# A CIN tower on one core: loads reordered, folds in two-dimensional blocks, longer feature instructions

### What is the reference?

```python
e = jnp.stack([tbl_f[ids[:, f]] for f in range(26)], axis=1)        # 512 x 26 x 32
x1 = jnp.einsum('bik,bjk,hij->bhk', e, e, W1) + b1[None, :, None]   # 128 maps
x2 = jnp.einsum('bik,bjk,hij->bhk', x1, e, W2) + b2[None, :, None]  # 128 maps
z = jnp.sum(jnp.concatenate([x1, x2], axis=1), axis=-1)             # 512 x 256
h = jnp.concatenate([z, dense_ctx], axis=1)                         # 512 x 272
h = jnp.maximum(h @ W_top1 + b_top1, 0.0)                           # 512 wide
h = jnp.maximum(h @ W_top2 + b_top2, 0.0)                           # 256 wide
y = h @ W_top3                                                      # 512 x 1
```

### Which lines change?

The tables are loaded in two parts each, 112 and 13 of their 125 partitions. w1 is loaded next, then the dense input, then the dense rows of `W_top1` and `b_top1`, which now come whole into a room beside the dense copy and are set into `wt1d` by four copies of ScalarE. The two bias loads stay behind w2, and what VectorE makes of the biases comes after the choice 2. The folds are found as two-dimensional blocks; the additions into `coef` signal fewer times; the feature and diag instructions, of 8 samples' columns each before, are of up to 32.

```diff
@@ -124,12 +124,14 @@
         bias_z = sb("bias_z", [P, 2])
 
         dense_in = sb("dense_in", [P, TILES, DENSE])
-        dense_sb = stack[:, :, :, :].rearrange("p l c r -> p (l c r)")[:, 0:TILES * P].rearrange(
-            "p (t m d) -> p t m d", t=TILES, m=MID1)
+
+        sums_room = stack[:, :, :, :].rearrange("p l c r -> p (l c r)")
+        dense_sb = sums_room[:, 0:TILES * P].rearrange("p (t m d) -> p t m d", t=TILES, m=MID1)
         denseT = sb("denseT", [P, TILES, P])
         dense_h = sb("dense_h", [P, MID1, TILES, P])
         wt1 = sb("wt1", [P, 2, TOP1])
         wt1d = sb("wt1d", [P, P])
+        wt1d_in = sums_room[0:DENSE + 1, TILES * P:TILES * P + TOP1]
         wt2 = sb("wt2", [P, MID1, TOP2])
         wt3 = sb("wt3", [P, MID2])
         bt2 = sb("bt2", [P, MID2])
...
-        folds = []
...
-        fold_runs = {}
-        for d, s, i, d2, i2, l2 in folds:
-            src, dst = ((i + s) % C, d * C + i), (l2, d2 * C + i2)
-            runs = fold_runs.setdefault((d2, (l2 - i2) % C), {}).setdefault((d, s), [])
-            if runs:
-                s0, t0, n = runs[-1]
-                if src == (s0[0] + n, s0[1] + n) and dst == (t0[0] + n, t0[1] + n):
-                    runs[-1] = (s0, t0, n + 1)
-                    continue
-            runs.append((src, dst, 1))
+        def fold_blocks():
+            def names(d, i, l):
...
+            left = {l * CW + r: names(*divmod(r, C), l) for r in range(HALF, PAIRS) for l in range(C)}
+            fits = lambda x, y: x in left and y in left[x]
+            blocks = []
...
+            return blocks
...
         fold_rounds = []
-        for by_source in fold_runs.values():
-            for n, runs in enumerate(by_source.values()):
-                if n == len(fold_rounds):
-                    fold_rounds.append([])
-                fold_rounds[n] += runs
+        met = []
+        for _, x, y, (ex, ey, k), (dx, dy, n) in fold_blocks():
+            cells = {y + a * ey + j * dy for a in range(k) for j in range(n)}
+            at = max([m + 1 for m, seen in enumerate(met) if seen & cells], default=0)
+            if at == len(fold_rounds):
+                fold_rounds.append([])
+                met.append(set())
+            fold_rounds[at].append((x, y, [ex, k], [ey, k], [dx, n], [dy, n]))
+            met[at] |= cells
         FOLDS = 1 + len(fold_rounds)
@@ -317,18 +351,18 @@
         def _(sp):
             sp.dma_start(ids_sb[:, :, :], ids.bitcast(U32).rearrange("(t p) f -> p t f", p=P)).then_inc(s_ids, 16)
             with nc.allow_non_contiguous_dma(reason="a few hundred biases"):
-                for j, f in enumerate(HOT):
-                    sp.dma_start(tab[0:TP, j, :], tables[f].rearrange("(p w) k -> p (w k)", p=TP)).then_inc(s_tab, 16)
+
+                for p0, p1 in ((0, TP // 16 * 16), (TP // 16 * 16, TP)):
+                    for j, f in enumerate(HOT):
+                        rows = tables[f].rearrange("(p w) k -> p (w k)", p=TP)
+                        sp.dma_start(tab[p0:p1, j, :], rows[p0:p1]).then_inc(s_tab, 16)
+                sp.dma_start(w1_sb[:, :, :], w1).then_inc(s_w1, 16)
                 sp.dma_start(dense_in[:, :, :], dense_ctx.rearrange("(t p) f -> p t f", p=P)).then_inc(s_dense, 16)
-                for m in range(MID1):
-                    sp.dma_start(wt1d[m * K:m * K + DENSE, :],
-                                 w_top1[2 * P:2 * P + DENSE, m * P:(m + 1) * P]).then_inc(s_wt1d, 16)
-                    sp.dma_start(wt1d[m * K + DENSE:m * K + DENSE + 1, :],
-                                 b_top1[m * P:(m + 1) * P].rearrange("(a n) -> a n", a=1)).then_inc(s_wt1d, 16)
+                sp.dma_start(wt1d_in[0:DENSE, :], w_top1[2 * P:2 * P + DENSE, :]).then_inc(s_dense, 16)
+                sp.dma_start(wt1d_in[DENSE:DENSE + 1, :], b_top1.rearrange("(a n) -> a n", a=1)).then_inc(s_dense, 16)
                 sp.dma_start(w2_nat, w2).then_inc(s_w2, 16)
-                sp.dma_start(w1_sb[:, :, :], w1).then_inc(s_w1, 16)
-                sp.dma_start(bias_in[:, 0:1], b1.rearrange("(p a) -> p a", a=1)).then_inc(s_w1, 16)
-                sp.dma_start(bias_in[:, 1:2], b2.rearrange("(p a) -> p a", a=1)).then_inc(s_w1, 16)
+                sp.dma_start(bias_in[:, 0:1], b1.rearrange("(p a) -> p a", a=1)).then_inc(s_bias, 16)
+                sp.dma_start(bias_in[:, 1:2], b2.rearrange("(p a) -> p a", a=1)).then_inc(s_bias, 16)
                 sp.dma_start(wt1[:, :, :], w_top1[0:2 * P, :].rearrange("(c p) n -> p c n", p=P)).then_inc(s_top, 16)
                 sp.dma_start(wt2[:, :, :], w_top2.rearrange("(c p) n -> p c n", p=P)).then_inc(s_top, 16)
                 sp.dma_start(wt3[:, :], w_top3.rearrange("(c p) a -> p (c a)", p=P)).then_inc(s_top, 16)
@@ -450,9 +484,12 @@
                 act.wait_ge(s_lo_pe, j + 1)
                 nc.scalar.copy(low[:, j, :], early_ps[j][:, :]).then_inc(s_low, 1)
             act.wait_ge(s_ones, 1)
-            act.wait_ge(s_dense, 16)
+            act.wait_ge(s_dense, 48)
             nc.scalar.copy(dense_sb[:, :, :, 0:DENSE],
                            dense_in[:, :, :].unsqueeze(2).to_broadcast([P, TILES, MID1, DENSE])).then_inc(s_spread, 1)
+            for m in range(MID1):
+                last = nc.scalar.copy(wt1d[m * K:m * K + DENSE + 1, :], wt1d_in[:, m * P:(m + 1) * P])
+            last.then_inc(s_wt1d, 1)
             act.wait_ge(s_dense_pe, 1)
 
             nc.scalar.copy(denseT[:, :, :].rearrange("d t (b q) -> d t q b", q=QUADS),
@@ -478,7 +515,7 @@
             for t in range(TILES):
                 if t == 1:
                     copy_turned(LATE, len(turn_banks))
-                    act.wait_ge(s_w1s, 1)
+                    act.wait_ge(s_bias_z, 1)
                     act.wait_ge(s_top, 64)
                 if t >= 1:
                     copy_z(t - 1, 0)
@@ -558,8 +595,7 @@
                                                ALU.is_equal, ALU.mult).then_inc(s_chosen, 1)
 
             choose(0)
-            dve.wait_ge(s_w1, 48)
-            nc.vector.tensor_scalar(bias_z[:, :], bias_in[:, :], float(K), None, ALU.mult).then_inc(s_w1s, 1)
+            dve.wait_ge(s_w1, 16)
             whole = w1_sb[:, :, :].rearrange("m i j -> m (i j)")
             clique_step = C * (FIELDS + 1)
@@ -578,22 +614,24 @@
                         nc.vector.tensor_copy(dst, diagonal(i0, j0, i1 - i0))
                     else:
                         nc.vector.tensor_tensor(dst, diagonal(i0, j0, i1 - i0), diagonal(j0, i0, i1 - i0), ALU.add)
-            nc.vector.tensor_copy(w1s[:, 2 * PAIRS:CW], bias_in[:, 0:1]).then_inc(s_w1s, 1)
             choose(1)
             for c in range(2):
                 x = slice(c * C, (c + 1) * C)
                 y = slice((1 - c) * C, (2 - c) * C)
                 nc.vector.tensor_tensor(cross[:, c, WRAP:WRAP + C, :], w1_sb[:, x, y],
                                         w1_sb[:, y, x].rearrange("m j i -> m i j"), ALU.add).then_inc(s_w1s, 1)
-            dve.wait_ge(s_w1s, 4)
+            dve.wait_ge(s_w1s, 2)
             for c in range(2):
                 nc.vector.tensor_copy(cross[:, c, 0:WRAP, :], cross[:, c, C:C + WRAP, :])
                 nc.vector.tensor_copy(cross[:, c, WRAP + C:EXT, :], cross[:, c, WRAP:2 * WRAP, :]).then_inc(s_w1s, 1)
             choose(2)
-            dve.wait_ge(s_w1s, 6)
+            dve.wait_ge(s_w1s, 4)
             dve.wait_ge(s_clear, 1)
             nc.vector.tensor_copy(cross_l[:, 0:C, 0:C],
                                   cross[:, 0, WRAP:WRAP + C, :].rearrange("m i l -> m l i")).then_inc(s_w1s, 1)
+            dve.wait_ge(s_bias, 32)
+            nc.vector.tensor_scalar(bias_z[:, :], bias_in[:, :], float(K), None, ALU.mult).then_inc(s_bias_z, 1)
+            nc.vector.tensor_copy(w1s[:, 2 * PAIRS:CW], bias_in[:, 0:1]).then_inc(s_w1s, 1)
             choose(3)
 
@@ -635,26 +673,26 @@
                 nc.vector.tensor_copy(feat[:, t % 2, c, :, ROWS:ROWS + WRAP],
                                       fields[:, 0:WRAP, :].rearrange("p f b -> p b f")).then_inc(s_wrap, 1)
 
-            def diag_of(t, c, g):
-
-                bs = slice(g * CHUNK, (g + 1) * CHUNK)
+            def diag_of(t, c, g0, g1):
+
+                bs = slice(g0 * CHUNK, g1 * CHUNK)
                 nc.vector.tensor_tensor(
                     diag[:, t % 2, bs, COL[c]:COL[c] + C, :],
-                    fields[:, :, bs].rearrange("p f b -> p b f").unsqueeze(3).to_broadcast([P, CHUNK, C, QUADS]),
-                    mask[:, :].unsqueeze(1).unsqueeze(1).to_broadcast([P, CHUNK, C, QUADS]),
-                    ALU.mult).then_inc(s_diag[c], 1)
-
-            def products_of(t, c, g):
-
-                if g == 0:
+                    fields[:, :, bs].rearrange("p f b -> p b f").unsqueeze(3).to_broadcast([P, (g1 - g0) * CHUNK, C, QUADS]),
+                    mask[:, :].unsqueeze(1).unsqueeze(1).to_broadcast([P, (g1 - g0) * CHUNK, C, QUADS]),
+                    ALU.mult).then_inc(s_diag[c], g1 - g0)
+
```

(129 more changed lines are left out.)

### What does the profiler show before the change?

How to read it: one execution, slowest core, us unless ns; L and a number is a source line. 1 busy time by engine, 2 the same in 40 slices (tenths; PEclk the granted TensorE clock), 3 DMA queues, 4 the chain that set the end, 5 groups by cost and what they waited for, 6 DMA issues and landing times.

```text
span 158.3 us, 3351 instructions
## 1 busy us (share of the span) xinstructions
PE 148.9 (94%) x1300; PEld 139.1 (88%) x1300; DVE 90.5 (57%) x281; ACT 79.4 (50%) x172; POOL 85.0 (54%) x95
## 2 busy tenths in 40 slices
PE   6799499999799999989999999999999999999984
PEld 5742279999699999989999999999999999999982
DVE  5950935978988999999790890169088010000020
ACT  7535058963437992412669501547930345791032
POOL 4777877777777777777777777777600000000000
DMA  2889400000000100100000100000000000000000
GB/s 47 178 347 303 119 19 12 14 15 21 12 12 12 17 15 14 19 13 12 12 17 14 19 13 12 12 17 14 15 4 2 0 4 0 0 0 4 2 0 1
DMA packets 6466, 5.40 MB, mean 34 GB/s; under 512 B 3449, under 2 KB 5937, under 8 KB 6322
## 3 DMA queue, kind: packets, MB, share of 16 engines
q1 hardware_dynamic: 3634, 3.74, 7.5%
q0 software_dynamic: 2816, 1.45, 5.2%
HBM read 5.18 MB, written 0.00 MB: 33 GB/s over the span
## 4 chain that ended last, share of the span: by engine, by line
PE 82%; DMA 5%; DVE 5%; SPq 4%; issue 2%; ACT 1%; DVEq 0%
PE ring_ps L883 31%; PE z_ps L913 25%; DMA bias_in<-in_L_rec_b_dram 5%; PE ring_ps L803 5%; PE h_ps L970 4%; PE h_ps L984 3%; PE h_ps L816 2%; PE h_ps L860 2%; DVE diag L641 1%; DVE coef L724 1%; PE ring_ps L984 1%; PE z_ps L816 1%; PE ring_ps L828 1%; PE h_ps L993 1%; PE ring_ps L860 1%
## 5 line engine op out<-in xcount | busy, mean ns | idle before, releaser
L352 POOL DMA_INDIRECT rows_sb<-in_tbl_dram,ids_sb x88 | 84.2, 957 | 28.1 <-issue 26.5
L883 PE MATMUL ring_ps<-diag,feat 128*109 128x108 f32 x512 | 52.2, 260 | 1.2 <-ACT crossT L405 0.7
L883 PEld LDWEIGHTS ring_ps<-diag,feat 128*109 128x109 f32 x512 | 50.6, 176 | 2.3 <-issue 2.2
L656 DVE TENSOR_TENSOR feat<-fields_ps,feat 128x728 f32<-128x728 f32 x32 | 27.8, 906 | 0.2
L373 ACT COPY mom<-ring_ps 109x448 f32<-109x448 f32 x32 | 17.0, 531 | 15.9 <-PE ring_ps L883 15.4
L913 PE MATMUL z_ps<-mom,coef_x 91*128 91x128 f32 x208 | 23.9, 275 | 0.0
L913 PEld LDWEIGHTS z_ps<-mom,coef_x 91*128 91x128 f32 x208 | 23.5, 192 | 0.0
L669 DVE TENSOR_TENSOR h_sb<-h_ps,dense_h 128x512 f32<-128x512 f32 (+1 forms) x5 | 2.9, 582 | 35.4 <-PE h_ps L970 35.4
L374 ACT COPY mom<-ring_ps 64x416 f32<-64x416 f32 x32 | 15.9, 498 | 0.2
L641 DVE TENSOR_TENSOR diag<-fields_ps,mask 128x416 f32<-128x416 f32 x28 | 15.2, 579 | 0.0
L618 DVE STREAM_TRANSPOSE fields_ps<-rows_sb 128x416 f32<-128x416 f32 (+2 forms) x12 | 4.7, 421 | 16.5 <-DMA rows_sb<-in_tbl_dram,ids_sb 12.1
(11 more groups left out here) (134 smaller groups left out, 163.7 us busy)
## 6 DMA issues: line engine op xcount, KB each, us to landing
feat<-in_L_rec_W_dram SPq DMA_DIRECT2D x1, 1664.0 KB, 7.5
rows_sb<-in_tbl_dram,ids_sb POOLq DMA_INDIRECT x88, 2.3
wt<-in_W_top_dram SPq DMA_DIRECT2D x2, 512.0 KB, 8.4
diag<-in_tbl_dram SPq DMA_DIRECT2D x4, 125.0 KB
w_sb<-in_L_rec_W_dram SPq DMA_DIRECT2D x1, 338.0 KB
wt1d<-in_W_top_dram SPq DMA_DIRECT2D x4, 8.0 KB
wt1d<-in_b_top_dram SPq DMA_DIRECT2D x4, 0.5 KB
ids_sb<-in_ids_dram SPq DMA_DIRECT2D x1, 52.0 KB, 2.1
```

The lines of the kernel that those rows point to most:

```text
L352: nc.gpsimd.indirect_dma_start(rows_sb[:, t, f * K:(f + 1) * K], None, tables[f], bass.IndirectOffsetOnAxis(ap=ids_sb[:, t, f:f + 1], axis ...
L656: nc.vector.tensor_tensor(dst, one.unsqueeze(2).to_broadcast([P, CHUNK, ND, C]), two, ALU.mult).then_inc(s_pairs[c], 1)
L883: last = nc.tensor.matmul(into[0:ROWS, b, 0:COLS * QUADS], feat[:, t % 2, c, s, 0:ROWS], diag[:, t % 2, s].rearrange("p l q -> p (l q)"), ...
```

### How long did it take before?

| | |
|---|---|
| time, median of 3 runs | 160.99 us (159.66 to 163.21) |
| the profiled execution | 160.07 us |
| its span | 158.3 us |
| TensorE matmul busy | 148.9 us (94%) |
| VectorE busy | 90.5 us (57%) |
| ScalarE busy | 79.4 us (50%) |
| GpSimd busy | 85.0 us (54%) |
| L883, moments, 512 matmuls | 52.2 us |
| L748, folds, 84 instructions | 7.3 us |

### Faster or slower?

New time over old: 0.9688, so faster.

The changed kernel takes 156.0 us (median of 10 runs, 155.18 to 156.25) against 160.96 us before (10 runs): a ratio of 0.9688, with a 95% interval of 0.9652 to 0.9725, 3.1% faster. A ratio and its interval leave out executions more than 1.5% above the fastest of the same kernel, so a ratio is not simply the quotient of two medians.

The account below looks back on a forecast made before the run. TensorE, busy 94% of the span, was taken to set the time, so only its holes could be won: 2.4 + 0.3 + 0.5 = 3.2 us, for a forecast of 157.6 us, range 155.3 to 160.0.

Parts of the forecast that it names:

- The wait for the biases is removed: Start-up: w1 loaded early, bias work moved behind three of four choices; TensorE's 2.4 us idle before its pick go.
- The dense input costs 0 to 1 us, about what the earlier tables give back: Start-up: dense input's spread waits for two more loads, behind w1, ScalarE gets four copies; 0 to 1 us, about offset.
- Two small waits closed, 0.3 and 0.5 us: TensorE's waits for additions into coef (0.3 us) and before tile 1's moments (0.48 us, summed as 0.5) go.
- The folds are mostly off the path: VectorE: 84 folds in 7.3 us take about half; with fewer feature starts they clear 0.48 us before tile 1's moments.
- Later tiles move along: Tiles after the start-up: bound by matmuls, they move along with the gain; the 88 gathers still end in time.

### Why was the prediction right, and where it was too small?

The main cause of the 3.1% is the start-up: in the traced pair 3.45 of the 4.8 us of span were won before TensorE's first product with w1s. There VectorE had waited for two small bias loads, behind the 1664 KB of w2, before it did work that needs only w1, and TensorE stood 2.4 us for the result. With that one wait put back ahead of w1s in the changed kernel, pick 1 (TensorE's picking of the second hot table's rows) started at 17.16 instead of 14.65 us and the time was 159.6 instead of 156.0 us.

The change reordered the loads, cut the tables' loads in two, deferred the bias work and shortened VectorE's lists. The forecast was 157.6 us with a range of 155.3 to 160.0 and 3.2 us won; 3.2 off the 160.99 us of before is 157.8, and no term stands for the other 0.2. Measured were 156.0 us, 5.0 us less than the 160.96 before, and 4.8 us of span in the traced pair. Point by point:

- **The wait for the biases is removed, 2.4 us: right.** The dense turn came 1.02 us earlier and pick 1 3.46, so 2.44 us are this wait. The forecast had w1 land at 9 to 11 us; it landed at about 8. It also needs w1's place: with w1 loaded behind w2 it landed at 14.0 us, TensorE stood 1.1 us, and the median was 157.4 us (156.7 in the two of its four executions that lost no clock).
- **The dense input costs 0 to 1 us, about what the earlier tables give back: mis-sized, and the main error in the traced pair.** The cost was right: behind row group 0 TensorE now stood 0.69 us for the dense input, and the dense turn came 1.02 us earlier where row group 0 came 1.87 earlier, a cost of 0.85. But the tables give back more than that: with them loaded whole in the changed kernel, row group 0 started at 8.59 instead of 6.33 us, the dense loads, which stand behind them in the queue, landed 1.9 us later (the copy that waits for them at 10.43 instead of 8.54), and the median was 158.1 us. The net is a gain where zero was put: 1.02 us in the trace of the changed kernel. How much it is varies with when the dense loads land: in the traces of two kernels with the same loads the dense turn started at 9.40 and 9.64 us instead of 9.00, which leaves 0.6 and 0.4 us.
- **The clock: no term.** The 3.2 us were read from a trace in which the granted clock never fell and were taken off a median in which it mostly had. 18 of 26 executions of the kernel before had a granted clock below full (median 161.2 us, against 159.8 at full clock), and none of 12 of the changed kernel. At full clock the gain of the medians is 3.8 us, 0.6 more than the sum; the other 1.2 us are this. With the bias wait alone put back, 9 of 10 executions lost clock again, and with the tables whole, or w1 behind w2, 2 of 4 each. So this gain comes with the stands that the change removed; it was won, and not foreseen.
- **Two small waits closed, 0.3 and 0.5 us: right in kind, too small.** The stretches around them became 0.66 and 0.71 us shorter. A stand of TensorE costs more than the idle time in its record. Before the change the 16 moments at the start of tile 1 waited 0.48 us and took 1.75. Without the wait they start at 65.47 us, 0.16 before the (modelled) end of the matmuls ahead of them at 65.63, and take 1.69. 0.48 + 0.16 + 0.06 is the 0.70 that was won. The chain of the changed kernel counts from the end of the piece before and shows both cases:

```profile
36.43 0.72 issue
37.15 1.75 PE ring_ps L920 x16
...
65.63 1.53 PE ring_ps L920 x16
67.16 1.80 PE h_ps L1007 x16
```

The first 16 still have a wait of 0.72 us before them and take 1.75 us; the second 16, at the start of tile 1, have none any more and add 1.53 to the chain. With VectorE's folds, features and additions put back, the two waits returned and the time was 157.1 us.

- **The folds are mostly off the path: right.** With only the folds put back, 84 instructions instead of 35, the time was 156.02 us, no change. So it was not they that cleared the 0.48 us, as the forecast had it together with the features; the features or the additions did, and which of the two was not run. The folds took 4.49 us instead of 7.35, not half. Both lists add the same 702 elements per partition, and each of the 49 dropped instructions saved 58 ns. The Trainium skill, page VectorE: DVE Perf Modes (section The TRN2 errata — SBUF-src ops pay a fixed extra latency per instruction), gives 58 cycles at 0.96 GHz for each instruction between SBUF tiles, 60 ns, and a cycle per element. The trace agrees with it on what an instruction less saves, but not on the total: by that row the 35 would take an estimated 2.8 us.
- **Later tiles move along: right.** From the first dense layer of tile 0 on, at 71.98 and 67.16 us, the two chains have the same pieces to the end, 4.8 us apart. The gathers, which did not become faster, were in time.

Why the cut at 112 helps: the DMA engines were busy for a share of 0.85 between 2 and 4 us, against 0.40 with whole tables, and with parts of 63 and 62, as many loads of the same bytes, the tables came later than whole, row group 0 at 12.37 us, and the time was 162.5 us. So it is where the partitions are cut, not that there are two loads. That a load's share of the engines is the largest divisor up to 16 of its partitions is the statement of the Trainium skill, page DMA: Bandwidth & Descriptors, section Why a DMA increments its semaphore by 16 and not by 1. The order of the three cuts agrees with it (5 engines for 125 partitions, 16 for 112, 9 and 2 for 63 and 62). No run here counted the engines; the busy shares times 16, estimates of 6.4, 13.6, and 10.2 falling to 3.4 engines, fit it.

### What carries over to other kernels?

Look in a start-up for small loads behind a large one whose wait stands ahead of work that does not need them; the place of the wait and the place of the load both count, and in the traces each was worth over 1 us here. When a load's number of partitions was 125, cutting it at a multiple of 16 sped up the load and what stood behind it in the queue; cutting it in half did the reverse. When you sum a gain, add to each wait of TensorE about 0.2 us for the overlap that the matmuls behind it lose. And look at the granted clock of every timed execution, not only of the traced one: a wait can cost more in the median than in a trace where the clock happened to hold.

### What did the runs show of the hardware that was not expected?

- A cut of 125 partitions in 112 and 13 raised the rate from 86 to 204 GB/s between 2 and 4 us; a cut in 63 and 62 made the first user of the tables 3.8 us later than no cut.
- Whether TensorE's clock falls after a stand differs between executions of one kernel. In the trace of the kernel before, it stood from about 15.7 to 18.1 us and the granted clock stayed at 1.00, but 18 of 26 other executions of it show a mean below full. In the trace with the bias wait put back in the changed kernel it stood 2.35 us, up to 17.16, and the clock was at 0.50 (1.2 instead of 2.4 GHz) from about 18.4 to 21.8 us, which cost 1.5 us more. The table sets the longest stand of each trace, other than the 1.5 us at the very start that all have, beside the executions that lost clock. Where in the untraced ones it fell is not on record, and four executions are few.

| kernel | longest stand in its trace | executions with a granted clock below full | times at full clock, us | times below, us |
|---|---|---|---|---|
| changed | 0.7 us | 0 of 12 | 155.18 to 156.25 | |
| changed, VectorE's lists as before | 1.2 us | 0 of 4 | 156.82 to 157.37 | |
| changed, folds as before | 1.2 us | 0 of 4 | 155.65 to 156.28 | |
| changed, w1 behind w2 | 1.1 us | 2 of 4 | 156.68, 156.69 | 158.18, 158.25 |
| changed, tables whole | 1.7 us | 2 of 4 | 157.14, 157.87 | 158.33, 159.07 |
| changed, bias wait put back | 2.35 us | 9 of 10 | 158.38 | 158.82 to 162.32 |
| before | 2.4 us | 18 of 26 | 159.35 to 160.41 | 159.5 to 162.69 |
| changed, tables in 63 and 62 | 5.3 us | 10 of 10 | | 161.47 to 163.5 |

- The same three dense loads landed so that the copy that waits for them started at 8.54, 8.94 and 9.18 us in three kernels whose loads are the same. With the dense turn now the thing TensorE waits for, that goes straight into the span.
